# Batch jobs of TensorE moved from between two scores to behind each group of value rounds, and dealt one per cycle

### What does this kernel compute?

```python
def attn_a(x):                                   # _L0_attn_a_ref
    q, k, v = heads(x @ Wq.T + bq), heads(x @ Wk.T + bk), heads(x @ Wv.T + bv)
    scores = q @ k.T / sqrt(16) - slope[h] * abs(i - j)      # causal: -inf above the diagonal
    return merge(softmax(scores) @ v) @ Wo.T + bo

def attn_b(X):                                   # _L0_attn_b_ref
    K, Q, V = split(X @ W_KQV.T)
    Q, K = rope(heads(Q)), rope(heads(K))
    return merge(softmax(causal(Q @ K.T / sqrt(16))) @ heads(V)) @ W_O.T

def ffn(x):                                      # _L0_ffn_ref
    xs = xf[tok]                                 # tokens sorted by expert, 2048 slots in all
    ys = ragged_dot(gelu(ragged_dot(xs, w1, n)), w2, n) * w[order]
    return zeros_like(xf).at[tok].add(ys) + bias

x = x + attn_a(layernorm(x))
x = x + ffn(layernorm(x))
x = x + attn_b(layernorm(x))
x = x + ffn(layernorm(x))
```

### Which lines change?

front and back, which gave each job a fixed step in a raster of 60 steps per chunk of 512 rows, are replaced by batch_jobs, which deals the jobs of TensorE out: one to each even step that is not in NO_JOB. A chunk's 16 jobs of the next batch and 4 of the batch before share 20 such slots, and the jobs of a batch take 5.75 pairs of heads. On TensorE and ScalarE the jobs of a cycle stand behind its fourth score, on TensorE behind the value rounds and on ScalarE behind the evacuations of ps_acc; the order of the ring follows. A v job now follows each two qk jobs, and the layer norm of a chunk begins 7 steps after its load is issued. The jobs "c" keep their steps.

```diff
--- before.py
+++ after.py
@@ -69,33 +69,54 @@
 C_HI, C_LO = 34, 6
 
 
-def front(f):
-
-    out = []
-    for c in range(NQ):
-        at = 60 * c
-        out += [(max(0, at - 40), ("ld", f, c, 0)), (at + 1, ("cs", f, c, 0))]
-        out += [(at + 3 + i, ("ln", f, c, i)) for i in range(NEWTON + 3)]
-        out += [(at + 10 + 2 * i, ("xt", f, c, i)) for i in range(CH)]
-        for u in range(4):
-            t = at + 18 + 6 * u
-            out += [(t, ("qk", f, c, 2 * u)), (t + 2, ("qk", f, c, 2 * u + 1)),
-                    (t + 4, ("sw", f, c, u)), (t + 5, ("sp", f, c, u)), (t + 11, ("st", f, c, u))]
-        out += [(at + 42 + 2 * i, ("v", f, c, i)) for i in range(CH)]
-    return out
-
-
-def back(r):
-
-    out = [(8, ("rl", r, 0, 0)), (24, ("rc", r, 0, 0)), (25, ("rs", r, 0, 0))]
-    for c in range(NQ):
-        at = 60 * c + 12
-        out += [(at + 18, ("bl", r, c, 0)), (at + 26, ("bm", r, c, 0))]
-        for i in range(CH):
-            out += [(at + 34 + 6 * i, ("y", r, c, i)), (at + 36 + 6 * i, ("ba", r, c, i))]
-        if routed(r, c):
-            out += [(at + 55, ("fn", r, c, 0))]
-        out += [(at + 56, ("bs", r, c, 0))]
+
+
+NO_JOB = (0, 16, 28, 36, C_HI, C_LO)
+
+
+def slots_from(t, n):
+
+    found = []
+    while len(found) < n:
+        if t % 2 == 0 and t % STEPS not in NO_JOB:
+            found.append(t)
+        t += 1
+    return found
+
+
+def batch_jobs(beta):
+
+    f = beta + 1 if beta + 1 < NB else None
+    r = beta - 1 if beta > 0 else None
+    out, loaded, xt_from = [], 0, 14
+    if r is not None:
+        out += [(8, ("rl", r, 0, 0)), (24, ("rc", r, 0, 0)), (25, ("rs", r, 0, 0))]
+    for c in range(NQ + 1):
+        norm = f is not None and c < NQ
+        proj = r is not None and c > 0
+        at = slots_from(xt_from, 20 if norm and proj else 16)
+        y_pos = (6, 8, 11, 13) if norm else (6, 8, 10, 12)
+        y_at = [at[k] for k in y_pos if proj]
+        if norm:
+            rest = [t for k, t in enumerate(at) if not (proj and k in y_pos)]
+            xt, turn = rest[:CH], rest[CH:]
+            out += [(loaded, ("ld", f, c, 0)), (xt[CH - 1], ("cs", f, c, 0))]
+            out += [(loaded + 7 + i, ("ln", f, c, i)) for i in range(NEWTON + 3)]
+            out += [(xt[i], ("xt", f, c, i)) for i in range(CH)]
+            for u in range(4):
+                q0, q1, v = turn[3 * u:3 * u + 3]
+                out += [(q0, ("qk", f, c, 2 * u)), (q1, ("qk", f, c, 2 * u + 1)), (v, ("v", f, c, u)),
+                        (q1 + 2, ("sw", f, c, u)), (q1 + 3, ("sp", f, c, u)), (q1 + 10, ("st", f, c, u))]
+            loaded = xt[CH - 1] + 2
+        if proj:
+            done = y_at[CH - 1] + 3
+            out += [(y_at[0] - 24, ("bl", r, c - 1, 0)), (y_at[0] - 14, ("bm", r, c - 1, 0))]
+            for i in range(CH):
+                out += [(y_at[i], ("y", r, c - 1, i)), (y_at[i] + 2, ("ba", r, c - 1, i))]
+            if routed(r, c - 1):
+                out += [(done, ("fn", r, c - 1, 0))]
+            out += [(done + 1, ("bs", r, c - 1, 0))]
+        xt_from = at[-1] + 2 if norm else at[0] + 60
     return out
 
 
@@ -115,9 +136,8 @@
 
     steps = [[] for _ in range(STEPS)]
     beta, p = divmod(g, PAIRS)
-    timed = (front(beta + 1) if beta + 1 < NB else []) + (back(beta - 1) if beta else [])
-    for t, job in sorted(timed, key=lambda x: x[0]):
-        if t // STEPS == p:
+    for t, job in sorted(batch_jobs(beta), key=lambda x: x[0]):
+        if min(t // STEPS, PAIRS - 1) == p:
             steps[t % STEPS].append(job)
     if g == NG // 2:
         for n, k in ((26, 0), (30, 1)):
@@ -133,8 +153,8 @@
 
 
 JOBS = [jobs_of(g) for g in range(NG)]
-BEFORE = in_order(front(0))
-AFTER = in_order(back(NB - 1))
+BEFORE = in_order(batch_jobs(-1))
+AFTER = in_order(batch_jobs(NB))
 
 
 AFTER_AT = {i: [] for i in range(2, ETILES)}
@@ -156,9 +176,8 @@
     seq = [j for j in BEFORE if j[0] in RING_JOBS] + [("c", 0, 1, 0)]
     for g in range(NG):
         for n in range(0, STEPS, 2):
-            seq += [("s", g, n, 0), ("s", g, n, 1), ("s", g, n + 1, 0)]
+            seq += [("s", g, n, 0), ("s", g, n, 1), ("s", g, n + 1, 0), ("s", g, n + 1, 1)]
             seq += [j for j in JOBS[g][n] if j[0] in RING_JOBS]
-            seq.append(("s", g, n + 1, 1))
     return seq
 
 
@@ -724,14 +743,14 @@
                     exp_block(g, n, 0)
                     exp_block(g, n, 1)
                     exp_block(g, n + 1, 0)
-                    for j in JOBS[g][n]:
-                        job(*j)
                     exp_block(g, n + 1, 1)
                     if n + 1 == LATE_EVAC and g % (NG // 2):
                         acc_evac(g - 1, 0)
                     for qt, at in EVAC_STEP.items():
                         if n + 1 == at:
                             acc_evac(g, qt)
+                    for j in JOBS[g][n]:
+                        job(*j)
                 if g % (NG // 2) == NG // 2 - 1:
                     acc_evac(g, 0)
                     experts(g // (NG // 2))
```

### Where does the old version spend its time?

One profiled execution on the slowest core, in us unless ns is written; L12 is line 12 of the kernel. 1 busy time (PEld: TensorE's weight loads), 2 busy tenths in 40 slices (PEclk: granted clock), 3 DMA queues, 4 the chain that ended last, 5 costly groups with the idle time before them and its releaser, 6 DMA issues.

```text
span 4979.1 us, 106866 instructions
## 1 busy us (share of the span) xinstructions
PE 4528.5 (91%) x41345; PEld 2590.5 (52%) x41345; DVE 2987.3 (60%) x3987; ACT 2877.8 (58%) x6419; POOL 813.5 (16%) x832
## 2 busy tenths in 40 slices
PE   4899999999999988999989999999999999899876
PEld 3454555555555544556855555555555555454565
DVE  3776676667666766663045667666776677675000
ACT  2466666667666655564235657666666667567211
POOL 3000001110111033220022320232122220100012
PEclk8899999999999998999978989999999999899798
DMA  6122223222332233234533322333233232220443
GB/s 164 42 57 51 50 65 78 71 68 45 79 77 67 57 87 92 70 75 129 188 108 79 92 67 52 80 99 93 45 89 86 77 74 53 63 56 22 138 158 126
DMA packets 238771, 406.97 MB, mean 82 GB/s; under 512 B 29324, under 2 KB 153484, under 8 KB 225164
## 3 DMA queue, kind: packets, MB, share of 16 engines
q1 hardware_dynamic: 235192, 391.76, 30.8%
q0 software_dynamic: 3072, 8.39, 0.5%
HBM read 264.25 MB, written 121.50 MB: 77 GB/s over the span
## 4 chain that ended last, share of the span: by engine, by line
PE 75%; ACT 8%; DVE 8%; issue 5%; DMA 3%; SPq 1%; POOL 1%; another core or an unknown queue 0%; ACTq 0%; DVEq 0%; POOLq 0%
PE ps_acc L810 23%; PE ps_r L761 19%; PE ps_p L784 10%; ACT probs L655 8%; PE ps_r L847 5%; DVE part_max L1009 4%; PE ps_r L894 4%; PE ps_p L883 4%; PE ps_r L851 3%; PE ps_r L855 2%; PE ps_r L767 2%; PE ps_p L790 1%; PE ps_r L841 1%; DMA hid_f<-rows_by_expert 1%; DVE stats L955 1%
## 5 line engine op out<-in xcount | busy, mean ns | idle before, releaser
L1009 DVE TENSOR_REDUCE part_max<-ps_p 128x2 f32<-128x1024 f32 (+3 forms) x2560 | 2658.2, 1063 | 1304.2 <-PE ps_p L784 841.6
L655 ACT ACTIVATE probs<-ps_r 128x512 f32<-128x512 f32 (+3 forms) x5120 | 2403.1, 535 | 1286.8 <-PE ps_r L761 647.0
L761 PE MATMUL ps_r<-q_stack,k_stack 54*128 54x512 f32 (+3 forms) x5120 | 1652.5, 444 | 36.0 <-ACT probs L655 13.3
L810 PE MATMUL ps_acc<-probs,v_head 128*17 128x256 f32 x18432 | 1344.0, 381 | 0.0
L784 PE MATMUL ps_p<-k_stack,q_stack 52*128 52x512 f32 (+3 forms) x5120 | 1146.6, 428 | 108.2 <-DVE part_max L1009 83.3
L761 PEld LDWEIGHTS ps_r<-q_stack,k_stack 54*128 54x128 f32 x5120 | 735.9, 190 | 686.1 <-ACT probs L655 491.3
L784 PEld LDWEIGHTS ps_p<-k_stack,q_stack 52*128 52x128 f32 x5120 | 573.9, 192 | 381.3 <-DVE part_max L1009 253.0
L810 PEld LDWEIGHTS ps_acc<-probs,v_head 128*17 128x17 f32 x18432 | 469.1, 98 | 515.2 <-ACT probs L655 100.1
L767 PE MATMUL ps_r<-id,mk 64*128 64x64 bf16 x4096 | 365.7, 199 | 0.0
L847 PE MATMUL ps_r<-xT,wqkv 128*128 128x256 f32 x1024 | 294.3, 416 | 46.6 <-ACT probs L655 40.0
L790 PE MATMUL ps_p<-id,mk 64*128 64x64 bf16 x4096 | 306.7, 200 | 0.0
(11 more groups left out here) (90 smaller groups left out, 2141.7 us busy)
## 6 DMA issues: line engine op xcount, KB each, us to landing
probs<-w_dram SPq DMA_DIRECT2D x60, 1024.0 KB, 8.2
q_stack<-parts SPq DMA_DIRECT2D x384, 128.0 KB
k_stack<-parts SPq DMA_DIRECT2D x384, 128.0 KB
parts<-pa SPq DMA_DIRECT2D x128, 256.0 KB, 2.5
parts<-pb SPq DMA_DIRECT2D x128, 256.0 KB, 3.3
o_sums<-acc_sb SPq DMA_DIRECT2D x1024, 17.0 KB
bk<-o_sums SPq DMA_DIRECT2D x64, 256.0 KB
bk<-recips SPq DMA_DIRECT2D x64, 256.0 KB
```

The lines of the kernel that those rows point to most:

```text
L655: act.activation(probs[:, at % PBUF, u, 0:QW - q0], block_bank(g, n, u)[:, q0:QW], ACT.Exp)\
L761: mm[u] = pe.matmul(block_bank(g, n, u)[:, q0:QW], ks[s][r, kb * P:(kb + 1) * P], qs[s][r, qt * QW + q0:(qt + 1) * QW], start=True, stop=True)
L810: mm = pe.matmul(ps_acc[tile:tile + DH + 1, first:e % 2 * D + D], v_head[:, beta % 2, kb, 2 * p + u, :], probs[:, at % PBUF, u, lo - q0:to ...
L1009: dve.tensor_reduce(part_max[:, :, qb, kc], ps_p[:, p1_banks(g, n), 0:w], AX_X, ALU.max)\
```

### How fast was the old version?

| | us |
|---|---|
| median of 3 runs (lowest, highest) | 5016.95 (5013.16, 5027.32) |
| the profiled execution, its own time | 4980.91 |
| its span | 4979.1 |
| TensorE matmul busy | 4528.5 (91%) |
| VectorE busy | 2987.3 (60%) |
| ScalarE busy | 2877.8 (58%) |
| GpSimd busy | 813.5 (16%) |
| mean granted clock of TensorE | 0.951 |

### What was expected?

TensorE's order was taken to set the pace in the pair loop. 600 x 0.23 = 138 us, cut to 100 to 115, plus perhaps 5 to 10 from the layer norm, led to 4902 us, range 4850 to 4960.

### Did it help?

Faster: a run takes 5.2% less time than it did.

| | before | after |
|---|---|---|
| median of 4 runs (lowest, highest), us | 5015.06 (5001.03, 5027.32) | 4750.57 (4746.78, 4771.25) |
| ratio to before, 95% interval | | 0.948 (0.945 to 0.952) |
| span of the profiled execution, us | 4979.1 | 4769.5 |
| its mean granted clock | 0.951 | 0.953 |
| TensorE matmul busy in it, us | 4528.5 | 4461.0 |

The kernel became 264 us faster by the medians and 210 us by the two profiled spans. The count of instructions is the same, 106,866. The chain that ended last is the work followed back from the last instruction, at each step to what it waited for.

What follows compares the result with a forecast made beforehand.

Steps and rivals of the forecast that it cites:

- the place's term: Pair loop on TensorE: idle time before a job, 0.23 us in about 600 cycles, 138 us, taken as 100 to 115 us.
- The count of cycles: Pair loop: norm and projection jobs, output jobs and turns of the maxima, several sharing a cycle, occupy about 600 cycles.
- The cut for narrow scores: Cycles with a narrow first score, or the lower clock level: shorter idle time, so 138 us became 100 to 115 us.
- The dealing: Layer norm of a batch's first chunk begins four steps later, behind its load; perhaps 5 to 10 us of VectorE's delays saved.
- The rival: ScalarE: a job's 0.47 us evacuation delays the next exponential in 687 jobs, costing 323 us, about 5225 us; slower 0.07.
- The turn of the upper maxima: Pair loop: it comes about 1.5 us later before the next pair needs it; named as a risk, without a cost.

### Why was the prediction right in its direction and too small in its size?

**The main cause was the place of the jobs, and the prediction named it.** In the kernel before, a job stood between the third score of a cycle and the second maximum unit, and its bank came free only with the first exponential. TensorE waited for that with nothing to do, and the unit, which could have filled the wait, came behind the job. With the jobs moved behind the value rounds and nothing dealt anew, the kernel took 4788.0 us against 4999.9 for the kernel before beside it. That is 212 us, where the whole change gave 264 us against its own 5015.06; the ratios are 0.957 and 0.948. After the change a long job costs the 1.06 us that its matmuls hold TensorE, as predicted.

**The unit hidden in the wait gives about half of this.** With the second unit put in front of the job, and all else as in the kernel before, the kernel took 4892.1 us, 108 us less than the kernel before beside it (47 to 144 us by the interval of the ratio). A qk job still started 0.67 us behind the third score, but the wait was filled. The maximum unit and the third score also run side by side. In the kernel after both start at 1224.64 us in one cycle, each on the rows of one of the two heads. The Trainium skill, page "TensorE: Matmul & The Clock Gate", section "Part 3: Packing small matmuls — row/col tiling", states that small matmuls at different places in the array run concurrently. By that rule the overlap is expected, and the trace agrees: the third score and the first of the unit's two matmuls share their start time.

**The step that failed was the size of the place's term.** The prediction took 0.23 us of idle time to come back in each of 600 cycles with a job, 138 us, and cut this down to 100 to 115 us. Measured alone, the place gave 212 us. The count of cycles was about right (619). Three things were mis-sized.

- 0.23 us was read from one cycle with a qk job and taken for all kinds. Measured as medians at full clock, the change gave back 0.28 us for a qk job, 0.23 for a v job, 0.30 for a y job, 0.40 for an xt job, and 0.34 and 0.48 us for the turns of the maxima (jobs "c") at steps 6 and 34. With 224 qk, 112 v, 112 y, 112 xt and 127 turns these make 224 x 0.28 + 112 x 0.23 + 112 x 0.30 + 112 x 0.40 + 64 x 0.34 + 63 x 0.48 = 219 us. The kernel before had its 687 jobs in 619 cycles, and jobs that shared one paid the wait once, which takes off an estimated 68 x 0.3 = 20 us. What is left, about 200 us, is near the 212 us that the place alone gave by the medians and the 4979.1 - 4789.7 = 189 us that it gave by the profiled spans (at granted clocks of 0.951 and 0.946).
- The short jobs gained more than the long ones. An xt job of two transposes cost 0.77 us before and 0.37 after. At one and the same step (12), with the place alone, an xt cycle fell from 3.42 to 3.12 us and a qk cycle from 4.04 to 3.81. Why a short job gains more was not tested by itself.
- The cut for narrow scores had the wrong sign. At step 34, where the first scores are 256 wide and the next 128, the cycle fell from 3.00 to 2.52 us, and at step 26 with a qk job from 3.76 to 3.38, against 3.96 to 3.72 at step 4, a cycle of full width. The wait for the exponential is indeed shorter there (0.18 us before the turn at step 34 in one cycle). But the unit behind the job takes no less: 0.41 us with its masks in that cycle, against 0.34 in a cycle of full width, and the new place lets it run beside the third score.

**The dealing was priced at 5 to 10 us and is worth more.** The prediction looked only at the layer norm of a batch's first chunk, which begins four steps later. With the new dealing alone the kernel took 4941.2 us, 59 us less than the kernel before beside it, while its jobs cost what they had cost. In the cycles its gain shows at the later chunks. The old raster ended the norm of a chunk two steps ahead of its first transpose, and the new dealing ends it 24 to 38 steps ahead for all but the first. The 21 cycles with the first transpose of a later chunk took 4.83 us on average before, 3.25 with the new dealing alone and 2.85 after the whole change. The seven of the first chunks took 3.95, 4.05 and 5.15 us, so where the prediction looked for its gain there was a loss.

With nothing but the norm of the later chunks 23 steps earlier the kernel took 4954.8 us against 4993.9 beside it, 39 us less. The ratios are 0.994 (0.990 to 0.998) for this and 0.989 (0.980 to 0.997) for the whole dealing, so a good part of the dealing's gain is the time of the norm, and how much is not settled. In the new place the same shift gave no gain clear of the noise, 4774.6 us with a ratio of 0.958 against 0.957 for the place alone and 0.948 for the whole change. What the dealing adds there, the evenness or something else, stays open.

Part of it went with the clock. The four runs with the new dealing alone had a median granted clock of 0.959 and the six of the kernel before beside them 0.9435. At the 36 us for 0.01 worked out below, this goes with an estimated 56 us, nearly all of the 59. No run separates the stalls from the clock. The two parts alone, 212 and 59 us, make 271 us, and the change 264.

**The rival did not happen.** The evacuation of a job, the ScalarE copy that empties its bank, might have delayed the next exponential by its 0.47 us. It starts 0.10 us behind the job's end and ends 0.02 us before that exponential, which starts 0.59 us behind its scores as without a job. The turn of the upper maxima, now later, left no long wait for its rows either: the one wait for them is of 3.1 us, as before.

**That the job should also stand behind the value rounds** is the smaller part: with the jobs between the fourth score and the value rounds the kernel took 4785.5 us, 35 us more than after the change by the medians (ratios 0.957 and 0.948 in two sessions, with intervals that just overlap). There a qk job starts 0.06 us later behind the fourth score than the value rounds do after the change, and the median qk cycle at full clock takes 3.78 us instead of 3.72.

### What carries over to other kernels?

Where one engine serves a ring of banks in a fixed order, look at what stands behind each wait: work that needs nothing of what is waited for belongs in front of it, and one swap of two steps was worth 108 us here. Price such a move for each kind of job and each width from its own cycles, as differences between cycles with and without the job at the same step. One cycle of one kind, as priced here, gave about half of the place's gain. Work of another engine that feeds such a job should end well ahead of it, but moving it earlier can move the stall to where it now lies: with the norm earlier the cycles with a v job rose from 3.97 to 4.37 us on average.

### What did the runs show of the hardware?

The kernel before took 4946.5 to 5018.3 us in 13 runs of one session, with a mean granted clock of 0.959 in the fastest and 0.939 in the slowest. That is (5018.3 - 4946.5) / 2.0 = 36 us for 0.01 of the clock. These are two windows of the kernel before (width, then the busy time of each engine, then the granted clock, the DMA share and GB/s), one with the stalls of a norm and one without:

```profile
1850.00:1875.00 25.00, 16.79 (x133) 8.19 (x134) 15.70 (x43) 9.06 (x22) 7.93 (x8) 0.73 0.13 46
1575.00:1600.00 25.00, 23.90 (x232) 13.38 (x228) 15.00 (x15) 15.59 (x36) 6.16 (x7) 1.00 0.39 114
```

In the first TensorE was busy for 16.79 of 25 us and the granted clock was 0.73, so it was for a part at the lower of its two levels (1.2 and 2.4 GHz). In the second it was busy for 23.90 us and the granted clock was 1.00. The Trainium skill, page "TensorE: Matmul & The Clock Gate", section "What's actually happening", says that the default state is throttled and that activity releases the throttle. The two windows agree with it.

The profiled run of the kernel before had 0.951 and took 4980.91 us, less than each of its four timed runs. That of the kernel after had 0.953, the lowest clock of its four (to 0.961), and took 4771.25 us, the most of them. This fits spans that differ by 210 us and medians that differ by 264: at nearly the same clock the change is worth some 210 us, and an estimated 50 us of the 264 went with a higher clock. That fewer stalls are what raised the clock of the kernels with the new dealing fits these numbers, but was not tested by itself.
